# Interleaved query blocks for causal attention, and layer-norm sums from a bfloat16 copy

**Trace summary.** The page is one execution under the profiler, slowest core; times in us unless marked ns, Lnnn a source line. Parts: engine busy times, 40 slices in busy tenths (PEclk is TensorE's granted clock), DMA queues, the critical chain, the costliest instruction groups (busy, mean ns, idle before and its releaser), DMA issues.

```text
span 7481.5 us, 63558 instructions; the slowest of 8 cores (7451.7 to 7481.5 us)
## 1 busy us (share of the span) xinstructions
PE 5474.0 (73%) x21193; PEld 1956.0 (26%) x21600; DVE 1884.5 (25%) x2796; ACT 1396.6 (19%) x2337; POOL 529.9 (7%) x600
## 2 busy tenths in 40 slices
PE   3676399188178769874886987588779748877986
PEld 1233144033022223321221332122224212222432
DVE  2710000000026630004662100355231025543001
ACT  0011011011024400003550000255100015540000
POOL 2410000000000020001002000100020010002001
PEclk8788699599588789996888999788889978988998
DMA  6335722935933314424322443432224343222432
GB/s 103 111 64 85 91 61 57 117 60 85 109 108 84 85 60 139 125 90 127 72 60 73 135 130 101 115 72 60 85 90 140 106 123 72 60 78 65 146 117 92
DMA packets 724711, 702.60 MB, mean 94 GB/s; under 512 B 287856, under 2 KB 664688, under 8 KB 713840
## 3 DMA queue, kind: packets, MB, share of 16 engines
q1 hardware_dynamic: 536944, 427.92, 20.5%
q0 software_dynamic: 27200, 102.76, 11.6%
q10 hardware_dynamic: 160256, 167.82, 7.0%
HBM read 742.45 MB, written 136.31 MB: 117 GB/s over the span
## 4 chain that ended last, share of the span: by engine, by line
PE 59%; DMA 16%; DVE 9%; another core or an unknown queue 8%; issue 3%; SPq 2%; POOL 1%; ACT 1%; DVEq 0%; ACTq 0%; POOLq 0%
PE pb L224 59%; DMA dbig<-dwc 6%; DVE rows_a L230 3%; DMA wob<-woc 3%; DMA ubig<-uwc 2%; DVE t L230 2%; DMA gbig<-gwc 2%; SPq L218 2%; POOL y_all L242 1%; DVE xln L230 1%; DMA qscr<-kstage 1%; DVE ao_all L230 1%; DMA kscr<-kstage 1%; DMA vscr<-kstage 1%
## 5 line engine op out<-in xcount | busy, mean ns | idle before, releaser
L230 DVE SCALAR_TENSOR_TENSOR sm<-pb,mask 128x512 f32<-128x512 f32 x1280 | 877.7, 691 | 2406.0 <-PE pb L224 2397.5
L224 PE MATMUL pb<-xln,wres 128*128 128x512 bf16 x3010 | 687.9, 389 | 394.9 <-ACT kstage L236 362.0
L236 ACT ACTIVATE pt<-sm 128x512 bf16<-128x512 f32 x1280 | 803.6, 630 | 328.5 <-DVE sm L230 325.8
L224 PE MATMUL pb<-h_all,dbig 128*128 128x512 bf16 x2760 | 664.8, 383 | 233.2 <-DMA dbig<-dwc 195.2
L224 PE MATMUL pb<-qh,kh 128*128 128x512 bf16 x1588 | 653.1, 442 | 81.1 <-DMA qh<-qscr 75.9
L224 PE MATMUL pb<-z_all,gbig 128*128 128x512 bf16 x2760 | 635.2, 382 | 58.6 <-DMA gbig<-gwc 34.3
L224 PE MATMUL pb<-z_all,ubig 128*128 128x512 bf16 x2756 | 622.5, 379 | 39.9 <-DMA ubig<-uwc 36.2
L224 PE MATMUL pb<-pt,vh 128*128 128x512 bf16 x1629 | 643.9, 395 | 9.9 <-issue 9.7
L224 PE MATMUL pb<-pt,ones_bf 128*1 128x512 bf16 x1664 | 645.3, 388 | 6.2 <-issue 2.5
L224 PE MATMUL pb<-wres,xln 128*128 128x512 bf16 x2007 | 450.6, 385 | 184.5 <-ACT kstage L236 182.4
L224 PEld LDWEIGHTS pb<-xln,wres 128*128 128x128 bf16 x3072 | 306.0, 100 | 776.9 <-issue 432.3
(11 more groups left out here) (57 smaller groups left out, 2908.5 us busy)
## 6 DMA issues: line engine op xcount, KB each, us to landing
gbig<-gwc SPq DMA_DIRECT2D x176, 512.0 KB, 4.7
ubig<-uwc SPq DMA_DIRECT2D x176, 512.0 KB, 4.9
dbig<-dwc ACTq DMA_DIRECT2D x352, 256.0 KB, 2.7
kh<-kscr SPq DMA_DIRECT2D x64, 1024.0 KB, 6.2
vh<-vscr SPq DMA_DIRECT2D x256, 256.0 KB, 7.3
xc<-xT SPq DMA_DIRECT2D x16, 2048.0 KB, 10.0
mask<-maskT SPq DMA_DIRECT2D x4, 8192.0 KB, 40.9
wob<-woc ACTq DMA_DIRECT2D x128, 256.0 KB, 2.7
```

What stands on the lines that cost most here:

```text
L224: return E.matmul(o, l, rr, start=st, stop=sp)
L230: return getattr(E, n)(*a, **k)
L236: return getattr(E, n)(*a, **k)
```

**Timings so far.**

| what | value |
|---|---|
| time, median of 2 runs | 7559.36 us (7468.26 to 7650.47) |
| profiled execution, its own time | 7483.07 us |
| profiled execution, span of the slowest core | 7481.5 us |
| TensorE matmul busy | 5474.0 us, 73% |
| VectorE busy | 1884.5 us, 25% |
| ScalarE busy | 1396.6 us, 19% |
| GpSimd busy | 529.9 us, 7% |
| chain that ended last, TensorE's share | 59% |
| chain that ended last, DMA's share | 16% |

**Computes.**

```python
def _L0_attn_ref(x, Wq, Wk, Wv, Wo):
    ...
    scores = jnp.einsum('bthd,bshd->bhts', q, k)
    mask = jnp.tril(jnp.ones((T, T), dtype=scores.dtype))
    scores = scores * mask
    attn = jax.nn.softmax(scores / T ** 0.5, axis=-1)
    out = jnp.einsum('bhts,bshd->bthd', attn, v).reshape(B, T, H * Dh)
    return out @ Wo
...
x = x + _layernorm(_L0_attn_ref(_layernorm(x, axis=-1), ...), axis=-1)
x = x + _layernorm(_L0_ffn_ref(_layernorm(x, axis=-1), ...), axis=-1)
```

**Modification.** Three things are changed. Rows are dealt to the two cores of a pair in blocks of 256, every second block to each core, instead of one half each; with that, the partner's tiles beyond 16 + 4 tb + 3 lie beyond the diagonal of query block tb on either core and are skipped, and those below 16 + 4 tb lie below it and take the way without a mask. The sums of skipped values go to bank 3 (before: bank 6), and the scores use three banks in turn (before: four). In the statistics, GpSimd converts each tile to bfloat16 first, and the sum's matmul reads the copy. The variable `pending_tail` is never given a value, so the lines with it emit nothing.

```diff
@@ build_nc
+    c.xbf = [A(f"xbf{i}", [128, 512], BF16, offset=o_small + 4096 + i * 1024) for i in range(2)]
@@ ln_stats
-        w = tw + (list(war_banks) if j == 0 else [])
-        evs = mm(c, c.pb[sum_bank][0:1, 0:n], c.onesc_f[:], tile,
-                 start=(j == 0), stop=(j == nt - 1), waits=w,
+        b = j % 2
+        ev_xb_j = pop(c, "tensor_copy", c.xbf[b][:, 0:n], tile,
+                      waits=tw + W(ev_sqmm[b]), inc=True)
+        evs = mm(c, c.pb[sum_bank][0:1, 0:n], c.ones_bf[:], c.xbf[b][:, 0:n],
+                 start=(j == 0), stop=(j == nt - 1),
+                 waits=[ev_xb_j] + (list(war_banks) if j == 0 else []),
                  inc=(j == nt - 1))
-        b = j % 2
         ev_sq_j = pop(c, "tensor_mul", c.sq[b][:, 0:n], tile, tile,
                       waits=tw + W(ev_sqmm[b]), inc=True)
@@ record_program, attention
-            comp = list(range(0, 4 * (tb + 1))) + list(range(16, NS))
-            skip = list(range(4 * (tb + 1), 16))
+            comp = (list(range(0, 4 * (tb + 1))) +
+                    list(range(16, 16 + 4 * tb + 4)))
+            skip = (list(range(4 * (tb + 1), 16)) +
+                    list(range(16 + 4 * tb + 4, NS)))
...
-                    ev_rsum = mm(c, c.pb[6][0:1, 0:128], c.ones_bf[:],
+                    ev_rsum = mm(c, c.pb[3][0:1, 0:128], c.ones_bf[:],
                                  c.vh[bh][:, u * 128:(u + 1) * 128],
                                  start=(si == 0), stop=(si == len(skip) - 1),
-                                 waits=([ev_vh] + W(ev_zbcopy)) if si == 0 else (),
+                                 waits=([ev_vh] + W(ev_r3_war)) if si == 0 else (),
                                  inc=(si == len(skip) - 1))
-                ev_revac = sop(c, "copy", c.r_R[:], c.pb[6][0:1, 0:128],
+                ev_revac = sop(c, "copy", c.r_R[:], c.pb[3][0:1, 0:128],
                                waits=[ev_rsum] + W(ev_rR_user), inc=True)
+                ev_r3_war = ev_revac
...
-                    sb_ = uu % 4
+                    sb_ = uu % 3
...
-                    if u < 4 * tb:
+                    if u < 4 * tb or (16 <= u < 16 + 4 * tb):
                         ev_e = sop(c, "activation", c.pt[:, u * 512:(u + 1) * 512],
                                    c.pb[sb_][:], AF.Exp, scale=INV_SQRT_T,
@@ kernel
-        perm = np.concatenate([np.arange(th * 2048, (th + 1) * 2048),
-                               np.arange((1 - th) * 2048, (2 - th) * 2048)])
+        blocks = np.arange(4096).reshape(16, 256)
+        perm = np.concatenate([blocks[th::2].ravel(), blocks[1 - th::2].ravel()])
...
-        maskc = (perm[:, None] <= tg[None, :]).astype(np.float32)
+        maskc = (perm[:, None] <= perm[None, :2048]).astype(np.float32)
```

More of the change, by code:

```diff
@@ L444, in record_program @@
     ev_rR_user = None
+    ev_r3_war = None
     ev_recip = None
@@ L469, in record_program @@
         ev_ae_all = []
+        pending_tail = None
         for h in range(H):
@@ L511, in record_program @@
             for uu in range(ncmp + 4):
+                if uu == 6 and pending_tail is not None:
+                    pending_tail()
+                    pending_tail = None
                 if uu < ncmp:
                     u = comp[uu]
-                    sb_ = uu % 4
+                    sb_ = uu % 3
                     ev_s = mm(c, c.pb[sb_][:], c.kh[bh][:, u * 128:(u + 1) * 128],
@@ L591, in record_program @@
             ev_ae_all.append(ev_ae)
+        if pending_tail is not None:
+            pending_tail()
+            pending_tail = None
         ev_b2_pe = r.mark("pe")
@@ L596, in record_program @@
             dbg_dump(c, "dpt", c.pt[:], [ev_b2_pe, r.mark("act")])
-        bank_war0 = [ev_stt.get(0), ev_stt.get(1), ev_stt.get(2), ev_stt.get(3),
+        bank_war0 = [ev_stt.get(0), ev_stt.get(1), ev_stt.get(2), ev_r3_war,
                      ev_pv_evac[0], ev_recip, ev_zbcopy, ev_pv_evac[1]]
@@ L849, in record_program @@
             ev_stt[j_] = ev_dbank_war[j_]
+        ev_r3_war = ev_dbank_war[3]
     r.wait("sync", r.mark("qout"))
@@ L881 @@
         b, th = core // 2, core % 2
-        perm = np.concatenate([np.arange(th * 2048, (th + 1) * 2048),
-                               np.arange((1 - th) * 2048, (2 - th) * 2048)])
+        blocks = np.arange(4096).reshape(16, 256)
+        perm = np.concatenate([blocks[th::2].ravel(), blocks[1 - th::2].ravel()])
         xTc = np.ascontiguousarray(x[b][perm, :].T)
-        tg = th * 2048 + np.arange(2048)
-        maskc = (perm[:, None] <= tg[None, :]).astype(np.float32)
+        maskc = (perm[:, None] <= perm[None, :2048]).astype(np.float32)
         in_maps.append(dict(xT=xTc, maskT=maskc, wq=wq, wk=wk, wv=wv, wo=wo,
@@ L895 @@
         b, th = core // 2, core % 2
-        out[b, th * 2048:(th + 1) * 2048, :] = res.results[core]["outT"].T
+        blocks = np.arange(4096).reshape(16, 256)
+        own = blocks[th::2].ravel()
+        out[b, own, :] = res.results[core]["outT"].T
     return out
```

**Effect.** The edit saved 3.2% of the run time.

The changed kernel is faster by 3.2%: the ratio to the kernel before is 0.9679, with a 95% interval of 0.9661 to 0.9697.

The account below looks back on a forecast made before the run. TensorE was taken to pace attention, and GpSimd to become the statistics' bound. The terms -350 + 46 - 36 + 140 + 55 = -145 us from 7483 gave about 7335, called 7320 us for shorter head-end waits; range 7200 to 7430 us.

Parts of the forecast that it names:

- the attention terms: In attention: 384 fewer score tiles -350 us, extra value sums +46 us, removed wait for the reciprocal's copy about -36 us.
- the loss in the statistics: GpSimd, converting ahead of each square, becomes the bound: +140 us in twelve statistics, +55 us in the opening normalization.
- the sums of the skipped values: In attention, each tile left out needs one more value-sum matmul, 1.44 us for 12: +46 us for 384.
- a wait that another PSUM bank removes: In heads that skip tiles, moved sums lose their 0.82 us wait for the previous head's reciprocal copy: about -36 us.
- the 0.91 us for a tile: Attention score tile on TensorE: 0.85 us read, 0.91 us estimated on average, for clock about 0.8 and slower tiles.
- The 15 us added for shorter waits at the head ends: Attention head ends: shorter waits could add a little gain, so 7320 us was said instead of about 7335.
- VectorE's relief worth nothing: In attention, moving mask multiplies off VectorE saves nothing, since VectorE waits for TensorE.
- a two-buffer loop passes on half of a delay: Opening normalization: load, statistics and application loop over two buffers, so 7 us more per chunk shows half, 16 times: +55 us.
- The strongest way to end slower: GpSimd's conversion takes twice its square (+400 us twelve statistics, +170 opening), short heads wait for key and value loads: about 7,800 us.

**Why the prediction was right in its direction and too small in its size.**

The forecast was 7320 us with a range from 7200 to 7430, a gain of about 145 us by its sum; the profiled executions differ by 250 us. The direction and the attention terms held, and the loss in the statistics was put more than twice too large (195 us forecast, 86.8 us measured).

**Main cause.** The gain comes from the 384 score tiles that are no longer computed. With all the partner's tiles computed again and everything else as changed, attention took 1967.4 us against 1667.1 us: 300.3 us, or 0.78 us for each tile. The four blocks show the same without an experiment: 12, 8, 4 and 0 tiles left out of a head gain 10.26, 7.27, 4.03 and -0.07 us.

**The attention terms: right.** The forecast took 350 us for the tiles, gave back 46 us for the sums of the skipped values, and took 36 us for a wait that another PSUM bank removes (0.82 us in 48 heads is 39 us): -340 us in all. Attention shrank by 343.7 us. A tile less its sum came to 0.78 us (0.79 forecast), a sum to 0.11 us. With the sums put back into the old bank alone, the kernel took some 44 us longer (7268 to 7272 us against 7220 to 7232 us), with the idle time of 0.82 us ahead of them back in the trace. That the total came within 4 us is in part luck: the tiles and the wait were each off by some 8 us, in opposite directions, and the 0.91 us for a tile was an estimate above the 0.85 us read. The 15 us added for shorter waits at the head ends did not come: TensorE waits 4.06 us there in both traces.

**VectorE's relief worth nothing: right.** With 384 mask multiplies given back to VectorE and the same tiles skipped, attention took 1666.2 us against 1667.1 us. VectorE's busy time fell from 1884.5 to 1354.2 us in the change, the largest shift on the page, and that shift is no part of the gain: VectorE had idle time, waiting for TensorE, into which the multiplies fit.

**The statistics: right mechanism, mis-sized.** The forecast said that GpSimd becomes the bound, +140 us in twelve statistics and +55 us in the opening. It does become the bound, but the two cost 58.0 and 28.8 us; with the statistics alone put back, they returned from 338.0 to 278.2 us and from 452.4 to 426.9 us. Three sizes were off.

- The conversion takes 0.609 us for 512 columns and 0.395 us for 256, where 0.72 and 0.45 were estimated from the bytes moved. The difference, 0.214 us for 256 columns, is 0.84 ns a column; the square's is (1.038 - 0.611) / 256 = 1.67 ns, twice that. So the cost goes with what is read, one float32 operand against two, and not with all bytes in and out, which are 6 against 10 an element; operands and bytes read, both 1 to 2, are not told apart here. The Trainium skill gives a mechanism that fits in "GPSIMD Engine Reference", section "Performance versus the Vector engine": its two read queues take turns on one port, and a body bound by that port, with at most two operations, runs at 1.03 cycles an element. At the page's 1.2 GHz that would be, as an estimate, 0.86 ns, and the trace agrees with its 0.84 ns for the conversion. The page's 2.6 cycles for two inputs are more than the 1.67 ns, or 2.0 cycles, of this square, where both inputs are the same tile and the output is bfloat16; an addition of two different float32 tiles into float32 takes 1.269 us for 512 columns in the same trace, against the square's 1.038 us.
- The two operations of a tile do not add up to 0.61 + 1.04 = 1.65 us: the next one starts before the one before it is recorded as done, and the spacing is 1.55 us. The Trainium skill advises to time GpSimd by the spacing of starts ("Perfetto Trace Analysis", section "GPSIMD Engine Instruction"), and the trace agrees.
- A statistic did not last 17 us before. From the last matmul ahead of it to the first use of the mean it took 27.0, 22.7 and 20.5 us in the three norms of a block, and takes 30.3, 28.3 and 25.9 us now. In the last norm GpSimd has also two of the 16 tiles ready in its buffers before TensorE arrives, so 14 tiles at 1.55 us (21.7 us) replace 16 at 1.07 us (17.2 us). In the first norm TensorE's first two tiles took 2.1 us each before, at a granted clock of 0.50 after 3.9 us of waiting (starts at 2699.32, 2701.40 and 2703.54); in the second norm two tiles did as well. GpSimd's pace now covers that. With the measured spacing alone the forecast's sum would have been 12 x 16 x (1.55 - 1.07) = 92 us; the tiles that GpSimd has ready (2 x 1.55 us in four norms) and those slow starts (some 2 us in eight) make, as an estimate, most of the step from there to 58.0 us.

In the opening, a chunk's statistics grew from 11.8 us (from the first operation on it to the last sum, one chunk of each trace) to 15.5 us, 3.7 us and not the 7 us assumed. Half of that is 1.85 us, and the opening lost 28.8 / 16 = 1.8 us a chunk. So the forecast's argument that a two-buffer loop passes on half of a delay fits; it was not tried by itself, and stays argued.

**The strongest way to end slower did not come.** It needed a conversion of twice the square's time, which is 0.6 times it, and short heads that wait for their loads; the wait for value loads ahead of the sums stayed at 191.4 us (190.7 before), all of it at the start of a block, though a head in the first block is down to 17.1 us.

**What to carry to other kernels.**

Where one program runs on all cores and a causal mask decides what can be skipped, the skip must hold for the worst core; dealing rows in small blocks to the cores makes the worst core's share equal to the others', and the skip that this allowed was worth 300 us here. Price removed work on the engine that the waiting engines name as their releaser, by the distance between its starts, and expect nothing from removing work from an engine that idles for it. Moving a sum's precision to a cheaper matmul by a conversion on a slower engine pays only while that engine has room: GpSimd's 1.04 us a tile already stood at TensorE's 1.07 us, and the conversion cost 87 us; with the skip kept and the statistics put back the kernel took 7131 to 7142 us, the shortest of all. What TensorE still waits for at the end of each head is larger than the wait that was taken away: some 4 us for the reciprocal on VectorE, 252.8 us over the 64 heads.

**What had not been expected of the hardware.**

TensorE's granted clock falls in the statistics once it has to wait for GpSimd at every tile. The windows of the last norm's statistics in block 1, and of the down projection ahead of it (us, then busy us and instructions of PE, PEld, DVE, ACT and POOL, granted clock, DMA share, GB/s), before:

```profile
3345.10:3365.60 20.50, 18.42 (x51) 4.20 (x50) 5.76 (x9) 0.00 (x0) 14.40 (x14) 1.00 0.01 1
...
3313.00:3345.00 32.00, 24.55 (x105) 9.46 (x105) 0.00 (x0) 0.00 (x0) 0.00 (x0) 1.00 0.32 99
```

And after:

```profile
3218.50:3244.40 25.90, 18.31 (x34) 2.88 (x32) 5.80 (x10) 0.00 (x0) 21.78 (x28) 0.57 0.00 0
...
3186.00:3218.40 32.40, 25.06 (x112) 9.85 (x110) 0.00 (x0) 0.00 (x0) 0.00 (x0) 1.00 0.34 104
```

The matmuls ahead of the statistics run at the full 2.4 GHz in both; within them the clock now falls to a mean of 0.57, and a matmul that took 0.38 us takes 0.59 us. With the statistics put back alone the same stage runs at 1.00 again, so the fall comes with the change in the statistics. It cost nothing that shows: GpSimd sets the pace there, and the gate and up projections that follow another such statistic took 1336.9 us against 1338.0 us. TensorE's busy time hardly differs, 18.42 us of 20.5 and 18.31 us of 25.9; the clock column shows that in the second it does less work in that time.

Three PSUM banks for the scores did as well as four: the last block, which skips nothing, took 550.1 us against 549.0 us, and 549.6 us with three banks and as many masked tiles as before.
